# Output weight and first block of the last stage prepared beside the attention's last half; last block stored in four pieces

### Which function is being tuned?

```python
# B=8, L=1024, D=512, 16 heads of 32
def reference(x, ctx, mask, Wq, Wk, Wv, Wo, W_r, W_k, W_v, mu_r, mu_k):
    q, k, v = split_heads(layernorm(x) @ Wq.T), split_heads(ctx @ Wk.T), split_heads(ctx @ Wv.T)
    attn = softmax(where(mask, q @ k.T / sqrt(32), -inf))
    x = x + merge_heads(attn @ v) @ Wo.T
    y = layernorm(x)
    y_prev = concatenate([zeros, y[:, :-1]], axis=1)
    xr = mu_r * y + (1 - mu_r) * y_prev
    xk = mu_k * y + (1 - mu_k) * y_prev
    return x + sigmoid(xr @ W_r.T) * (square(relu(xk @ W_k.T)) @ W_v.T)
```

### What does the change do?

In `attend`, the load of the first block of `finish`, of its inverses and of the two mix vectors is issued at the end of the last half but one. In the last half TensorE turns `Wo` into the four PSUM banks that the score maxima used, VectorE splits it, then divides and splits the first block. The tiles of this hand-over (`q_first`, `pair`, `whole`) live through all three programs. In `finish`, the first product comes first, the twelve banks of the other weights are turned after its first three tiles, four each; the load of block 1 no longer waits; GpSimd's division of block 1 waits for the first four mixed pieces. In the last block each of four pieces of the result is made whole and stored by itself.

```diff
 # attend
+            def load_first_stage():
+                sp.wait_ge(stored[0], 16 * G)
+                sp.wait_ge(inverse_stored, 16 * (NB * G - 1))
+                sp.dma_start(a_in[:], attended_of[0, :, :, 0:BLK].rearrange("g p t -> p g t")).then_inc(a_loaded, 16)
+                for h in range(HG):
+                    sp.dma_start(a_half[1][h * DH:(h + 1) * DH, :, :].bitcast(F32),
+                                 inverse_of[0, 0, h:h + 1, :, :].broadcast_to([DH, G, BLK])).then_inc(a_loaded, 16)
+                for k in range(2):
+                    sp.dma_start(mus[k][:], mu[k].rearrange("(c p) -> p c", p=P), allow_slow_non_contiguous=True
+                                 ).then_inc(mu_loaded, 16)
...
+                if n == NH - 2:
+                    load_first_stage()
...
+            def turn_wo(c):
+                if c == 0:
+                    pe.wait_ge(loaded[0], 16)
+                    pe.wait_ge(m_free, made(len(fills) - 1))
+                for o in range(C):
+                    last = nc.tensor.transpose(m_bank[c][:, o * P:(o + 1) * P], nat[0][:, o, c * P:(c + 1) * P], ident[:])
+                last.then_inc(wo_turned, 1)
...
+                    if n == NH - 1 and u in WO_BEHIND:      # (4, 6, 8, 10)
+                        turn_wo(WO_BEHIND.index(u))
...
-            for n in range(NH - 3, NH):
-                invert(n)
+            invert(NH - 3)
+            for c in range(C):
+                dve.wait_ge(wo_turned, c + 1)
+                nc.vector.tensor_copy(wo[0][:, c, :], m_bank[c][:]).then_inc(wo_high, 1)
+                dve.wait_ge(wo_high, c + 1)
+                nc.vector.tensor_tensor(wo[1][:, c, :], m_bank[c][:], wo[0][:, c, :].bitcast(F32), ALU.subtract
+                                        ).then_inc(wo_low, 1)
+            invert(NH - 2)
+            dve.wait_ge(a_loaded, 16 + 16 * HG)
+            for g in range(G + 2):
+                if g < G:
+                    nc.vector.tensor_tensor(a_in[:, g, :], a_in[:, g, :], a_half[1][:, g, :].bitcast(F32), ALU.mult
+                                            ).then_inc(a_divided, 1)
+                if 0 < g <= G:
+                    dve.wait_ge(a_divided, g)
+                    nc.vector.tensor_copy(a_half[0][:, g - 1, :], a_in[:, g - 1, :]).then_inc(a_high, 1)
+                if g > 1:
+                    dve.wait_ge(a_high, g - 1)
+                    nc.vector.tensor_tensor(a_half[1][:, g - 2, :], a_in[:, g - 2, :], a_half[0][:, g - 2, :].bitcast(F32),
+                                            ALU.subtract).then_inc(a_low, 1)
+            invert(NH - 1)
 # finish
+        w_bank = a_bank + t_bank
         def later_turns(tt):
-            return range(2 * C + 2 * tt, 2 * C + 2 * tt + 2)
+            return range(C * tt, C * tt + C) if tt < 3 else range(0)
...
-            load_a(0, 0)
-            load_inverse(0, 0)
-            sp.dma_start(w_in[2][:], weights[2].rearrange("(o p) c -> p o c", p=P)).then_inc(w_loaded[2], 16)
+            sp.dma_start(w_in[1][:], weights[2].rearrange("(o p) c -> p o c", p=P)).then_inc(w_loaded[1], 16)
             load_x(0, 0)
-            sp.dma_start(w_in[3][:], weights[3].rearrange("(o p) c -> p o c", p=P)).then_inc(w_loaded[3], 16)
-            for k in range(2):
-                sp.dma_start(mus[k][:], mu[k].rearrange("(c p) -> p c", p=P), allow_slow_non_contiguous=True).then_inc(mu_loaded, 16)
+            sp.dma_start(w_in[2][:], weights[3].rearrange("(o p) c -> p o c", p=P)).then_inc(w_loaded[2], 16)
+            load_a(0, 1)
             load_x(0, 1)
-            sp.wait_ge(first_high, G)
-            sp.wait_ge(first_low, G)
-            load_a(0, 1)
...
             raise_power(0)
+            pool.wait_ge(mix_low, C)
             divide(1)
...
-            for m in range(2 * C):
-                if m >= 4:
-                    pe.wait_ge(w_low, m - 3)
-                turn_weight(m, v_bank[m % 4])
-            pe.wait_ge(w_low, 2 * C)
             attention_out(0, 0)
+            pe.wait_ge(w_low, 3 * C)
             turn(0)
-            pe.wait_ge(w_low, 4 * C)
...
+                if not ahead and j == NB - 1:
+                    for tt in range(TT):
+                        dve.wait_ge(v_done, n * TT + (tt + 1))
+                        nc.vector.tensor_tensor(final[:, tt, :], v_bank[tt][:], gate[:, tt, :], ALU.mult).then_inc(v_free, 1)
+                        dve.wait_ge(v_free, n * (2 * TT) + (2 * TT + tt + 1))
+                        nc.vector.tensor_tensor(final[:, tt, :], final[:, tt, :], x1[j][:, tt, :], ALU.add
+                                                ).then_inc(final_made, 1)
+                    return
...
+                if isinstance(n, int) and n == NB * B - 1:
+                    for tt in range(TT):
+                        sp.wait_ge(final_made, n * TT + TT + tt + 1)
+                        sp.dma_start(out[i, j * BLK + tt * P:j * BLK + (tt + 1) * P, :], final[:, tt, :]).then_inc(stored, 16)
```

More of the change, by code:

```diff
@@ L105, in project @@
 def project(nc, x, ctx_in, weights, mask, ident, identity_made, q_half, k_half, v_rows, mask_rows, q_group, k_group,
-            spare, q_first, k_first, part_max, neg_max, max_half):
+            spare, out_tiles, q_first, k_first, part_max, neg_max, max_half):
     with ExitStack() as ctx:
@@ L128, in project @@
         q_out = [sb(f"q_out{s}", [P, C, BLK], F32R) for s in range(2)]
-        k_out = [sb(f"k_out{s}", [P, C, BLK], F32R) for s in range(2)]
-        v_out = sb("v_out", [P, TT, D])
+        k_out, v_out = out_tiles
         nat = spare + [v_out]
@@ L525, in attend @@
 def attend(nc, q_half, k_half, v_rows, mask_rows, inverse_rows, ident, attended, weights, nat, loaded, q_first, k_first,
-           part_max, neg_max, max_half):
+           part_max, neg_max, max_half, first_stage):
     with ExitStack() as ctx:
@@ L552, in attend @@
         INVERT = 6
+        WO_BEHIND = (4, 6, 8, 10)
         W = BLK // DH
@@ L586, in attend @@
         stored = [sem(f"stored{p}") for p in range(2)]
+        wo, a_in, a_half, attended_of, inverse_of, mus, mu = first_stage
+        a_loaded = sem("a_loaded")
+        mu_loaded = sem("mu_loaded")
+        wo_turned = sem("wo_turned")
+        wo_high = sem("wo_high")
+        wo_low = sem("wo_low")
+        a_divided = sem("a_divided")
+        a_high = sem("a_high")
+        a_low = sem("a_low")
         block = ctx.enter_context(nc.Block())
@@ L679, in _ @@
             sp.wait_ge(inverse_stored, 16 * NH)
+            sp.wait_ge(mu_loaded, 32)
         @block.tensor
@@ L833, in _, with finish @@
                     combine(NH - 1)
-            for n in range(NH - 3, NH):
-                invert(n)
-def finish(nc, x, attended, inverse, mu, weights, ident, nat, loaded, out):
+            invert(NH - 3)
[19 more added lines that the diff above has]
+            invert(NH - 1)
+def finish(nc, x, attended, inverse, weights, ident, nat, loaded, first_stage, out):
     with ExitStack() as ctx:
@@ L849, in sem @@
             return ctx.enter_context(nc.semaphore("c_" + name))
-        a_in = sb("a_in", [P, G, BLK])
-        a_half = [sb(f"a_half{s}", [P, G, BLK], F32R) for s in range(2)]
+        wo, a_in, a_half, _, _, mus, _ = first_stage
         x1 = [sb(f"x1_{j}", [P, TT, D]) for j in range(NB)]
@@ L861, in finish @@
         gate, final = nat
[L862 to L865, removed]
+        w = [[sb(f"w{k}_{s}", [P, C, D], F32R) for s in range(2)] for k in range(3)]
+        wk, wr, wv = w
+        w_in = [nat[1], act_sq, mixed]
         rest = [sb(f"rest{k}", [P, C]) for k in range(2)]
@@ L875, in finish @@
         v_bank = [ctx.enter_context(nc.psum_tensor(f"c_v{k}", [P, BLK], F32)) for k in range(4)]
-        w_loaded = loaded + [sem(f"w_loaded{k}") for k in range(2)]
+        w_loaded = [loaded[1]] + [sem(f"w_loaded{k}") for k in range(2)]
         w_turned = sem("w_turned")
@@ L879, in finish @@
         w_low = sem("w_low")
[L880 to L883, removed]
         rest_made = sem("rest_made")
@@ L920, in finish @@
         block = ctx.enter_context(nc.Block())
-        def weight_bank(m):
-            return v_bank[m % 4] if m < 2 * C else a_bank[m % 2]
+        w_bank = a_bank + t_bank
         def later_turns(tt):
-            return range(2 * C + 2 * tt, 2 * C + 2 * tt + 2)
+            return range(C * tt, C * tt + C) if tt < 3 else range(0)
         @block.sync
@@ L951, in stage @@
                     load_inverse(*after)
-                sp.wait_ge(final_made, n * TT + 2 * TT)
-                sp.dma_start(out[i, j * BLK:(j + 1) * BLK, :].rearrange("(t p) c -> p t c", p=P), final[:]
-                             ).then_inc(stored, 16)
+                if isinstance(n, int) and n == NB * B - 1:
+                    for tt in range(TT):
+                        sp.wait_ge(final_made, n * TT + TT + tt + 1)
+                        sp.dma_start(out[i, j * BLK + tt * P:j * BLK + (tt + 1) * P, :], final[:, tt, :]).then_inc(stored, 16)
+                else:
```

(51 more changed lines are left out.)

### What does the profiler show before the change?

How to read it: one execution, slowest core, us unless ns; L and a number is a source line. 1 busy time by engine, 2 the same in 40 slices (tenths; PEclk the granted TensorE clock), 3 DMA queues, 4 the chain that set the end, 5 groups by cost and what they waited for, 6 DMA issues and landing times. The chain is left out here.

```text
span 3107.0 us, 46779 instructions
## 1 busy us (share of the span) xinstructions
PE 3028.2 (97%) x16048; PEld 2002.1 (64%) x16048; DVE 2172.3 (70%) x3801; ACT 1551.8 (50%) x2894; POOL 1775.8 (57%) x1353
## 2 busy tenths in 40 slices
PE   8999999999999999999999999999976999999998
PEld 6888888755555555555555555555525888888887
DVE  5444445677777777777777777777726877877875
ACT  3222222166666666666666666666642433443342
POOL 0000001089999999999999999999961222222120
PEclk9999999999999999999999999999988999999999
DMA  6656556552323232323232333323113233223221
GB/s 218 214 192 212 193 200 203 164 138 70 97 70 97 70 97 70 91 77 95 73 89 78 83 84 82 86 78 89 50 49 95 67 95 108 84 78 108 95 68 54
DMA packets 209838, 331.15 MB, mean 107 GB/s; under 512 B 40010, under 2 KB 74850, under 8 KB 209666
## 3 DMA queue, kind: packets, MB, share of 16 engines
q1 hardware_dynamic: 209668, 329.01, 35.2%
HBM read 209.20 MB, written 118.10 MB: 105 GB/s over the span
## 5 line engine op out<-in xcount | busy, mean ns | idle before, releaser
L805 DVE TENSOR_REDUCE part_max<-b_m 128x1 f32<-128x512 f32 x2002 | 1232.6, 679 | 384.1 <-PE b_m L56 384.0
L764 POOL TENSOR_TENSOR b_acc<-b_acc,b_prob 128x512 f32<-128x512 f32 x1024 | 1275.3, 1295 | 0.0
L791 ACT ACTIVATE b_prob<-b_score 128x512 f32<-128x512 f32 x2048 | 1037.6, 622 | 260.3 <-PE b_score L689 144.6
L701 PE MATMUL b_out<-b_prob,b_v_in 128*32 128x512 f32 x4096 | 494.3, 600 | 1.0 <-ACT b_prob L791 1.0
L689 PE MATMUL b_score<-q_first,k_first 99*128 99x512 f32 x1024 | 422.3, 417 | 4.9 <-DMA q_first<-max_half 3.7
L689 PE MATMUL b_score<-b_q_stack,b_k_stack 99*128 99x512 f32 x1024 | 421.8, 418 | 4.8 <-DMA b_q_stack<-max_half 3.8
L56 PE MATMUL b_m<-b_k_stack,b_q_stack 97*128 97x512 f32 x1024 | 405.0, 401 | 0.0
L56 PE MATMUL b_m<-k_first,q_first 97*128 97x512 f32 x978 | 388.2, 402 | 0.0
L764 POOL TENSOR_TENSOR b_acc<-b_prob 128x512 f32<-128x512 f32 x256 | 321.1, 1289 | 90.7 <-ACT b_prob L791 90.7
L689 PEld LDWEIGHTS b_score<-b_q_stack,b_k_stack 99*128 99x128 f32 x1024 | 192.5, 189 | 186.7 <-issue 105.1
L689 PEld LDWEIGHTS b_score<-q_first,k_first 99*128 99x128 f32 x1024 | 194.2, 190 | 181.1 <-issue 106.5
(11 more groups left out here) (111 smaller groups left out, 3520.3 us busy)
## 6 DMA issues: line engine op xcount, KB each, us to landing
q_half<-a_q_out SPq DMA_DIRECT2D x32, 1024.0 KB, 6.4
k_half<-a_k_out SPq DMA_DIRECT2D x32, 1024.0 KB, 5.4
q_first<-q_half SPq DMA_DIRECT2D x96, 256.0 KB, 4.6
k_first<-k_half SPq DMA_DIRECT2D x192, 128.0 KB
b_q_stack<-q_half SPq DMA_DIRECT2D x96, 256.0 KB, 4.4
b_k_stack<-k_half SPq DMA_DIRECT2D x192, 128.0 KB
a_x_in<-in_x_dram SPq DMA_DIRECT2D x16, 1024.0 KB, 7.4
a_c_in<-in_ctx_dram SPq DMA_DIRECT2D x16, 1024.0 KB, 5.3
```

The lines of the kernel that those rows point to most:

```text
L701: last = nc.tensor.matmul(out_bank[h * DH:(h + 1) * DH, :], v_in[p][:, kc, h * DH:(h + 1) * DH], prob[kc][:, h, :], tile_position=(0, h * DH),
L764: nc.gpsimd.tensor_tensor(total[:, h, :], prob[0][:, h, :] if kc == 1 else total[:, h, :], prob[kc][:, h, :], ALU.add).then_inc(pool_added, 1)
L791: nc.scalar.activation(prob[kc][:, h, :], score[place(n, u) % RING][:], ACT.Exp).then_inc(read_out, 1)
L805: nc.vector.tensor_reduce(part_max[t % 2][:, col, j:j + 1], bank[:], mybir.AxisListType.X, ALU.max).then_inc(m_free, 1)
```

### How fast was the old version?

| | us |
|---|---|
| median of 3 runs | 3108.89 (3107.81 to 3109.16) |
| profiled execution, its own time | 3108.81 |
| span of the profiled execution | 3107.0 |
| TensorE busy (share of the span) | 3028.2 (97%) |
| VectorE busy | 2172.3 (70%) |
| ScalarE busy | 1551.8 (50%) |
| GpSimd busy | 1775.8 (57%) |

### What happened to the run time?

Change in run time: -0.59%.

| | before | after |
|---|---|---|
| median, us | 3109.00 (3107.81 to 3109.16, 4 runs) | 3090.19 (3088.89 to 3092.55, 4 runs) |
| ratio, 95% interval | | 0.9941 (0.9929 to 0.9953) |
| span of the profiled execution, us | 3107.0 | 3088.2 |

The change takes 18.8 us, or 0.6%. The profiled spans differ by the same 18.8 us, so the two traces can be laid side by side.

A forecast was written before the change was run, and what follows sets the result against it. The prediction followed the path of waits, changed at the seam between attention and last stage and at the kernel's end: 13 (seam) + 1.5 (division) + 3 (end) - 0.5 (attention) = 17 us gained, so 3092 us, range 3086 to 3099.

The forecast's parts named there:

- the seam: Between attention and the last stage: output weight and first block ready at its opening, statistics near 2339, 13 us gained.
- a slower end of attention: Attention's last half, with added transposes, splits and loads: 0.5 us charged for VectorE slowing GpSimd.
- the earlier start of the product: At the last stage's opening: first output product can start near 2318.1 instead of 2333.89, 15.8 us earlier.
- the weight turns between its tiles: First output product: four more banks, about 0.44 us each; with later loads, less a saved split, 2 to 3 us back.
- GpSimd's later division of the second block: Last stage: waiting for the first mix saves 3.7 us in normalisation, most returns beside the second mix; 1.5 us gain.
- the tail: Kernel's end: storing the last block by quarters gains 3 us.
- an earlier last issue: Kernel's end: by quarters the last store is issued about 1.7 us earlier, part of the 3 us.
- a smaller last transfer: Kernel's end: the last store moves a quarter of the bytes, part of the 3 us.

### Why was the prediction right, and where it was not?

**Main cause: the first block's load, division and split left the path between attention and the last stage (the seam).** The forecast was 3092 us (3086 to 3099), and 3090.19 us was measured. With weight and block prepared in the last stage again, and the rest of the change kept, the kernel took 3106.22 us: 16.0 of the 18.8 us hang on the seam. The block is what sets it. With the weight alone prepared early the kernel took 3107.6 us, no better than with nothing prepared early; with the block alone, 3094.56 us. In the kernel before, the output weight's turns ran beside the block's load, so taking them out alone shortens nothing: the product then waited 17.2 us after the stage opened, 10.8 us of it for the load to land and 6.3 us for VectorE. Only once the block is ready do the turns become the longest thing left, worth 4.4 us. One part was not tested alone: the four banks of `W_k`, turned ahead of the first product before, are turned behind its first tile in the changed kernel and in the last two kernels named. It can be worth about 2 us at most, an estimate: eight banks were split 7.3 us after the opening in the kernel before, four let the product start after 5.1 us in the kernel with the block alone.

**The seam's size: 13 us forecast, less 0.5 us for a slower end of attention; 16.0 us measured by undoing it.** From the opening of the stage to the layer norm's statistics the traces give 14.0 us. The forecast counted 15.8 us from the earlier start of the product and gave 2 to 3 us back for the weight turns between its tiles; the traces show 15.6 us and 1.5 us given back. Most of the rest lies at the end of attention, which was forecast to lose 0.5 us and came 1.7 us sooner.

The forecast's reason for that charge, VectorE slowing GpSimd, was the wrong way round. GpSimd's last 16 sums took 19.8 us before and after. It was VectorE that stood: the first division of the block took 6.60 us, where the other three took 0.68 us each, and ended 0.55 us after GpSimd's sums did. In the timeline of the changed kernel, taken engine by engine:

```profile
2299.56 6.60 DVE L881 TENSOR_TENSOR whole<-whole,pair 128x512 f32<-128x512 f32 x1
...
2299.40 6.21 POOL L800 TENSOR_TENSOR b_acc<-b_acc,b_prob 128x512 f32<-128x512 f32 x5
```

It cost nothing, since the split was done 1.0 us before the softmax sums that VectorE needs next had landed.

What shortened the end of attention is TensorE's clock. The matmuls that add up the last softmax sums ran at a mean granted clock of 0.63 before and took 4.6 us; after, at 1.00, they took 2.8 us. The windows (stretch, its length, busy us and count for PE, PEld, DVE, ACT, POOL, granted clock, DMA share, GB/s), the first of the kernel before, the others of the kernel after:

```profile
2307.10:2311.70 4.60, 4.48 (x24) 0.94 (x24) 0.00 (x0) 0.03 (x1) 0.00 (x0) 0.63 0.01 0
...
2288.90:2292.30 3.40, 3.40 (x17) 0.81 (x20) 0.00 (x0) 1.04 (x3) 3.40 (x4) 0.52 0.00 0
2305.60:2308.50 2.90, 2.78 (x24) 0.68 (x24) 2.90 (x6) 0.32 (x1) 0.01 (x1) 1.00 0.27 93
```

Before, TensorE ran at 1.00 up to a gap of 2.4 us ahead of them; after, that gap was 0.4 us, since a slow stretch (granted clock 0.52) came at 2288.9 to 2292.3 us and delayed its earlier work, hidden behind GpSimd's sums. The traces of the kernels with the weight alone and with the block alone show a slow stretch at the same work (0.52 and 0.53) and 1.00 in the sums too. The first has no block loads there and the second no extra transposes, so neither is needed for it; why the slow stretch moved stays open. The gain itself repeats: the last half takes 40.5 to 41.4 us in the five traces of kernels that prepare something early, and 42.4 and 42.7 us in the two that do not.

**The step that failed: GpSimd's later division of the second block was forecast to gain 1.5 us, what was left of 3.7 us saved in the normalisation after most had come back in the mix.** It costs 5.1 us: without the wait the kernel took 3085.13 us against 3090.19 us. The forecast took the overlap of the kernel before (normalisation 6.18 us beside the division) for one that the changed kernel would still have. But the changed order already ends it. No weight splits follow the last output product any more, so the statistics follow at once, and the normalisation is over when the division's inverses land: without the wait it took 1.91 us as well. The wait has nothing left to protect, and moves the division into the second mix. There two pieces of VectorE's mix (`c_part`), about 0.5 us each, take 5.2 us together; ScalarE's split of block 1 comes 2.5 us later; TensorE, which waits behind it, stands for 7.0 us and not 1.8, and does its next 24 matmuls, of the `W_k` product, in 8.49 us and not 5.73. In these two traces the 2.4 us of VectorE's delay (the two kernels' turns begin 0.1 us apart) and the 2.8 us of slow clock make the 5.1 us. The clock's share is not the same in every trace: the changed kernel with a single last store has the same wait, and its 24 matmuls took 7.09 us.

In the old order, where the wait does end a real overlap, no gain shows either: the kernel before with only the wait and the new tail was 2.7 us faster than the kernel before, and the tail alone accounts for 3.8. That leaves a loss of 1.1 us, which is not clear of noise (the 95% interval of the 2.7 us reaches from 0 to 5.9 us); the two traces give 0.6 us, 37.0 us before and 37.7 us with the wait from the statistics to the output product of block 1.

**The tail, the last block finished and stored in four pieces: 3 us forecast, 3.8 us measured.** With one store put back the kernel took 3094.0 us. The mechanism was as forecast, an earlier last issue and a smaller last transfer. The 1.7 us of the first came out; the second was counted at 1.3 us and took 2.2 us off (4.65 us from the last issue to the end before, 2.4 us after).

That the total came so near is in part luck, for its errors took from each other: the seam and attention's end together were put 3.5 us too low and the tail 0.8 us, and the later division was given 1.5 us of gain where, in the old order, it took about 1.1 us. The parts are not independent either. Without the wait the seam would have been worth about 20 us, an estimate: the 3109.0 us of before, less 3.8 us for the tail, against 3085.13 us.

### What carries over to other kernels?

When two preparations run beside each other ahead of a step, moving the shorter one away gains nothing; find the longer one by moving each alone. When a change shifts an order, ask anew which overlaps are left before adding a wait against one of them: the wait may guard an overlap that the new order has already ended, and make another. At the end of a kernel, finish and store the last block piece by piece, so that only the last piece's sum and transfer follow the last product.

### What did the runs show of the hardware?

A VectorE instruction with its operands in SBUF was held here by GpSimd for as long as GpSimd worked. A `tensor_scalar` that takes 0.48 us took 4.80 us beside a GpSimd instruction of 4.75 us that had begun before it. The Trainium skill, on its page SBUF — State Buffer, section "Who interferes with whom", states that VectorE and GpSimd share a pair of SBUF ports, that a VectorE instruction in a mode that uses two ports, or one with two SBUF inputs against a GpSimd instruction that reads SBUF, contends for it, and that whichever issues first has the pair for its whole instruction while the other blocks. This case's trace agrees for the single long instruction; whether the `tensor_scalar` ran in such a mode no run here shows. It goes further in attention's last half: there one `tensor_tensor` of VectorE, with both inputs in SBUF, was held for 6.60 us, across five GpSimd instructions of 1.28 us that followed each other, and not only until the first of them was done.

TensorE's clock made 2.8 us of the 5.1 us that the wait cost, and the 1.7 us at the end of attention. After 7.0 us without a matmul the 24 matmuls of the `W_k` product ran at a mean granted clock of 0.65; without the wait, after 1.8 us, at 1.00. The length of the gap alone does not settle it: in the kernel before, the same 24 ran at 0.77 (7.36 us) after 2.2 us, and in the changed kernel with a single last store at 0.80 (7.09 us) after 6.8 us. The means are mixes of the two levels, 1.2 and 2.4 GHz; the turns of the first block, after 7.1 us without a matmul, ran at 0.50 throughout. So 2.4 us of delay on another engine cost 1.4 to 2.8 us more in TensorE's clock here.

The issue of the two mix vectors' loads took the DMA-issuing engine 4.51 and 3.18 us at the opening of the last stage, behind 5 MB of other loads, and 0.46 and 0.51 us beside attention, behind 2 MB. It is the place in the queue and not the small load: with the weight alone prepared early, a 1 MB load of `x` stands at that place, and its issue took 5.04 us.
